# Edge codes stored once instead of in eight shifted copies, in a graph layer with experts

## The diff under test

The codes are stored once, as a flat table. A chunk read takes its offset in edges (the index stands on the last axis of a view of the table), so the eight copies, the split of an index into shift and place, and the 15 spare edges in each group's room go. The 28 tiles by counts stay; their chunks are computed without the spare. The two rows of chunk constants, which GpSimd wrote with two iotas for each run of equal chunk counts, are spread by ScalarE from short rows that GpSimd makes, and lie in other buffers than before. The chunk starts are spread after group 1 instead of group 2, the chunk reads of groups 3 and 4 come before the second addition of GpSimd to that group (the rows) instead of after it, and VectorE makes the statistics of group 3 before the search for the starts goes on. The copy of each run's start no longer waits for the code copies. Waits for the eight copies become waits for one; a few constants and small loads change place.

```diff
@@ -63,21 +63,14 @@
     return E * (math.sqrt(min(hi, N) / N) - math.sqrt(min(lo, N) / N))
 
 
-
-
-ALIGN = 16
-SHIFTS = P // ALIGN
-COPY_ROWS = -(-E // P) + 1
-
-
-def chunks_for(lo, hi, spare=0):
+def chunks_for(lo, hi):
 
 
     m = expected(lo, hi)
-    return math.ceil((m + 4 * math.sqrt(m) + spare) / P)
-
-
-GROUP_CHUNKS = [[chunks_for(t * P + q * GD, t * P + (q + 1) * GD, ALIGN - 1) for q in range(TG)] for t in range(T)]
+    return math.ceil((m + 4 * math.sqrt(m)) / P)
+
+
+GROUP_CHUNKS = [[chunks_for(t * P + q * GD, t * P + (q + 1) * GD) for q in range(TG)] for t in range(T)]
 TILE_CHUNKS = [sum(c) for c in GROUP_CHUNKS]
 TILE_COL = [sum(TILE_CHUNKS[:t]) for t in range(T + 1)]
 COUNT_COLS = TILE_COL[T]
@@ -243,7 +236,9 @@
 
         xn_table = nc.dram_tensor("xn_table", (N, 2 * D), F16).ap()
         slot_table = nc.dram_tensor("slot_table", (X * CAP, ROW), F32).ap()
-        code_table = nc.dram_tensor("code_table", (SHIFTS * COPY_ROWS, P), I32).ap()
+        code_table = nc.dram_tensor("code_table", (E,), I32).ap()
+
+        code_windows = code_table[0:E // P * P].rearrange("(n a) -> n a", a=P)
         first_table = nc.dram_tensor("first_table", (EDGE_ROWS,), F32).ap()
         start_table = nc.dram_tensor("start_table", (ROUNDS * P,), I32).ap()
         chunk_table = nc.dram_tensor("chunk_table", (3, P * PER), F32).ap()
@@ -382,8 +377,13 @@
             sums_flat[:, 3 * P * PER + k * P * PER // 2:3 * P * PER + (k + 1) * P * PER // 2].bitcast(F16).rearrange(
                 "p (k e) -> p k e", k=PER) for k in range(2))
 
-        base_row, turn_row = (gath_flat[0:1, k * P * PER:(k + 1) * P * PER] for k in range(2))
-        chunk_row = sums_flat[0:1, 0:P * PER]
+        base_row = chunk_row = stage_flat[0:1, 0:P * PER]
+        TURN_TILE = GROUPS[-3][0]
+        turn_row = res[0:1, TURN_TILE * GROW // 2:TURN_TILE * GROW // 2 + P * PER]
+        assert TURN_TILE * GROW // 2 + P * PER <= NT * GROW // 2
+
+        group_row = start_row.bitcast(F32)[:, 0:NG]
+        turn_from = sb("turn_from", [1, max(ALL_CHUNKS)])
         assert 4 * P * PER <= 4 * EN + EDGE_ROWS + 2 * ROUNDS * ROW_EDGES
         assert o <= (NT + 1) * CNT, o
 
...
@@ -496,9 +496,9 @@
                 eng.wait_ge(gather_summed, u + 1)
 
         CONSTS = 5 * 16
-        SPREAD_GROUP = 2
+        SPREAD_GROUP = 1
         CLEARS = 7
-        CHUNK_READS = {3: range(0, PER // 2), 4: range(PER // 2, PER)}
+        CHUNK_READS = {3: range(0, PER // 2 + 1), 4: range(PER // 2 + 1, PER)}
         POOL_CONSTS, IDENT_MADE, THRESHOLDS_MADE = 10, 3, 2
         block = ctx.enter_context(nc.Block())
 
@@ -514,8 +514,6 @@
                              x[g * G * P:(g + 1) * G * P, :].rearrange("(t p) d -> p t d", p=P)).then_inc(x_in[g], 16)
 
             load_x(0)
-            sp.wait_ge(last_set, 1)
-            sp.dma_start(next_first[0:EP - 1, :], edges[1:EP, 0:2]).then_inc(next_in, 16)
             load_x(1)
             sp.wait_ge(firsts_made, 1)
             sp.dma_start(first_table.rearrange("(p n) -> p n", p=EP), firsts[:, :]).then_inc(firsts_stored, 16)
@@ -523,30 +521,24 @@
             sp.wait_ge(firsts_stored, 16)
             sp.dma_start(firsts_wide, first_table.rearrange("(a n) -> a n", a=1).to_broadcast([P, EDGE_ROWS])
                          ).then_inc(firsts_in, 16)
-            sp.wait_ge(chunk_set, 1)
+            sp.wait_ge(chunk_set, 2 * len(RUNS))
             for k, row in enumerate((base_row, turn_row)):
                 sp.dma_start(chunk_table[k:k + 1, :], row).then_inc(chunk_stored, 16)
             sp.wait_ge(codes_made, 1)
+            sp.dma_start(code_table.rearrange("(p n) -> p n", p=EP), code_i.bitcast(I32)).then_inc(code_stored, 16)
             for g in range(3, 6):
                 load_x(g)
             sp.wait_ge(tail_cleared, 1)
             sp.dma_start(rows[0:LAST, NT - 1, 0:D], x[(NT - 1) * P:N, :]).then_inc(x_in[6], 16)
-
-            def store_codes(k):
-                at = (k * COPY_ROWS + 1) * P - k * ALIGN
-                sp.dma_start(code_table.rearrange("r n -> (r n)")[at:at + E].rearrange("(p n) -> p n", p=EP),
-                             code_i.bitcast(I32)).then_inc(code_stored, 16)
-
-            store_codes(0)
             sp.wait_ge(room_set, 1)
             sp.dma_start(room_table.rearrange("(a n) -> a n", a=1), room_row).then_inc(room_stored, 16)
+            sp.wait_ge(last_set, 1)
+            sp.dma_start(next_first[0:EP - 1, :], edges[1:EP, 0:2]).then_inc(next_in, 16)
             sp.wait_ge(chunk_stored, 32)
             for k, at in enumerate((chunk_base, chunk_turn)):
                 sp.dma_start(at, chunk_table[k, :].rearrange("(p k) -> p k", p=P)).then_inc(chunk_const_in, 16)
             sp.wait_ge(room_stored, 16)
             sp.dma_start(room[:, :], room_table.rearrange("(p r) -> p r", p=P)).then_inc(room_in, 16)
-            for k in range(1, 5):
-                store_codes(k)
 
             start = [sp.alloc_register("sp_start")]
 
@@ -594,21 +586,20 @@
             sp.wait_ge(starts_stored, 16)
             sp.dma_start(next_start[0:P - 1, :], start_table[1:1 + (P - 1) * ROUNDS].rearrange("(p r) -> p r", p=P - 1)
                          ).then_inc(next_start_in, 16)
-            for k in range(5, SHIFTS):
-                store_codes(k)
-            sp.wait_ge(ranges_found, 1)
-            sp.dma_start(range_table.rearrange("(p n) w -> p n w", p=EP), ranges[:, :, :]).then_inc(ranges_stored, 16)
             for g in range(2, len(GROUPS)):
                 store_xn(g)
                 store_res(g)
-                if g == SPREAD_GROUP:
-
-                    sp.wait_ge(chunk_row_made, len(RUNS) + 1)
+                if g == SPREAD_GROUP + 1:
+
+                    sp.wait_ge(chunk_row_made, len(RUNS))
                     sp.dma_start(chunk_table[2:3, :], chunk_row).then_inc(chunk_stored, 16)
                     sp.wait_ge(chunk_stored, 48)
                     sp.dma_start(chunk_in, chunk_table[2, :].rearrange("(p k) -> p k", p=P)).then_inc(chunk_in_in, 16)
                 store_rows(g)
                 if g == SPREAD_GROUP + 2:
+                    sp.wait_ge(ranges_found, 1)
+                    sp.dma_start(range_table.rearrange("(p n) w -> p n w", p=EP), ranges[:, :, :]).then_inc(ranges_stored, 16)
+                if g == SPREAD_GROUP + 3:
                     sp.wait_ge(starts_ready, 16)
                     for u in range(3):
                         gather_ixs(u, 0)
@@ -696,14 +687,13 @@
             nc.gpsimd.iota(row_found[:, 0, :], [[P, ROUNDS]], base=T * P - NG * P, channel_multiplier=P * ROUNDS,
                            allow_small_or_imprecise_dtypes=True).then_inc(pool_consts, 1)
 
-            own(nc.gpsimd.memset(gath_flat[0:1, 0:2 * P * PER], 0.0))
-            own.wait()
-            for g, n, c, at in RUNS:
-                for row, pattern, base in ((base_row, [[NT, n], [0, c]], NT * g), (turn_row, [[0, n], [P, c]], 0)):
-                    own(nc.gpsimd.iota(row[:, at:at + n * c].rearrange("p (n c) -> p n c", c=c), pattern, base=base,
-                                       channel_multiplier=0, allow_small_or_imprecise_dtypes=True))
-            own.wait()
-            nc.gpsimd.engine_nop().then_inc(chunk_set, 1)
+
+            nc.gpsimd.iota(group_row, [[NT, NG]], base=0, channel_multiplier=0,
+                           allow_small_or_imprecise_dtypes=True).then_inc(chunk_from_set, 1)
+            nc.gpsimd.iota(turn_from[:, :], [[P, max(ALL_CHUNKS)]], base=0, channel_multiplier=0,
+                           allow_small_or_imprecise_dtypes=True).then_inc(chunk_from_set, 1)
+            for row in (base_row, turn_row):
+                nc.gpsimd.memset(row[:, COUNT_COLS:P * PER], 0.0).then_inc(chunk_from_set, 1)
             own(nc.gpsimd.memset(ident[:, :], 0.0))
             own.wait()
             nc.gpsimd.affine_select(out=ident[:, :], in_=ident[:, :], compare_op=ALU.not_equal, fill=1.0, base=0,
...
@@ -753,17 +744,17 @@
                     v = res_stage[:, b, 0:n, :]
                     nc.gpsimd.tensor_tensor(v, v, b_l_sb[:, :].unsqueeze(1).to_broadcast([P, n, D]),
                                             ALU.add).then_inc(res_biased, n)
+                if g in CHUNK_READS:
+                    pool.wait_ge(code_stored, 16)
+                    pool.wait_ge(chunk_ix_made, 1)
+                    for k in CHUNK_READS[g]:
+                        nc.gpsimd.indirect_dma_start(
+                            chunk_edges[:, k, :], None, code_windows,
+                            bass.IndirectOffsetOnAxis(ap=chunk_ix[:, k:k + 1], axis=1)).then_inc(chunk_edges_in, 16)
                 pool.wait_ge(xs_ready, g + 1)
                 v = rows[:, t0:t0 + nt, 0:D]
                 nc.gpsimd.tensor_tensor(v, v, beta_sb[:, :].unsqueeze(1).to_broadcast([P, nt, D]),
                                         ALU.add).then_inc(r_biased, nt)
-                if g in CHUNK_READS:
-                    pool.wait_ge(code_stored, 16 * SHIFTS)
```

(50 more changed lines are left out.)

## The program it belongs to

```python
N, D, E = 6250, 256, 200000           # nodes, width, edges; dst is sorted, and dense at low nodes
xn = layernorm(x)
agg = segment_sum(xn[src], dst) / max(degree, 1)
f = layernorm(gelu(agg @ W_l.T + b_l + xn @ W_r.T)) * gamma + beta
x = x + f + xn
h = layernorm(x)                      # then a mixture of 8 experts, one for each token
idx, prb = argmax(softmax(h @ gate_w + gate_b)), its probability
y = (relu(h @ w1[idx] + b1[idx]) @ w2[idx] + b2[idx]) * prb     # capacity 1.25 * N / 8 per expert
x = x + y
```

## Baseline

| what | value |
|---|---|
| time, median of 3 runs (range) | 1528.39 us (1527.39 to 1531.29) |
| the profiled execution: time, span | 1535.75 us, 1534.0 us |
| busy in the span: TensorE, VectorE, GpSimd, ScalarE | 1275.1, 1007.8, 753.2, 485.9 us |
| chain that ended last, shares: TensorE, GpSimd, issue, VectorE, DMA | 47, 30, 11, 5, 4% |
| code copies stored | 8 of 781.2 KB |
| store of four tiles of res_table, 512 KB | lands after 2.6 us (median of the first 215 us) |
| 8 count matmuls (line 878) in one piece of the chain | 0.67 us |
| mean DMA rate in 0 to 215 us | 173 GB/s |

### Profiler output for the unedited kernel

One profiled execution on the slowest core, in us unless ns is written; L12 is line 12 of the kernel. 1 busy time (PEld: TensorE's weight loads), 2 busy tenths in 40 slices (PEclk: granted clock), 3 DMA queues, 4 the chain that ended last, 5 costly groups with the idle time before them and its releaser, 6 DMA issues.

```text
span 1534.0 us, 23814 instructions
## 1 busy us (share of the span) xinstructions
PE 1275.1 (83%) x8529; PEld 1016.9 (66%) x8529; DVE 1007.8 (66%) x2304; ACT 485.9 (32%) x1053; POOL 753.2 (49%) x658
## 2 busy tenths in 40 slices
PE   0364336999599999899999999982999999999995
PEld 0243225899499988788888878771567657657754
DVE  6996289999377767767676458785157346446436
ACT  0455224233133333333333355641321321231220
POOL 9553868888777877777777001343022012012112
PEclk9777768999799999999999997865999999999998
DMA  6444539323333333333333093223030230221200
GB/s 200 175 178 178 169 110 288 93 87 87 95 94 93 87 89 92 88 95 91 94 95 90 26 381 131 103 89 92 4 98 14 91 104 14 95 100 31 94 1 9
DMA packets 100151, 158.92 MB, mean 104 GB/s; under 512 B 19821, under 2 KB 77287, under 8 KB 99665
## 3 DMA queue, kind: packets, MB, share of 16 engines
q1 hardware_dynamic: 71492, 88.02, 17.3%
q0 software_dynamic: 27088, 68.62, 14.9%
q10 hardware_dynamic: 1472, 0.96, 0.3%
HBM read 106.26 MB, written 54.73 MB: 105 GB/s over the span
## 4 chain that ended last, share of the span: by engine, by line
PE 47%; POOL 30%; issue 11%; DVE 5%; DMA 4%; ACT 2%; SPq 0%; POOLq 0%; DVEq 0%; ACTq 0%
POOL gath L779 27%; PE pH L1042 14%; PE pR L1055 13%; PE pR L974 3%; PE pR L893 3%; PE pR L894 3%; PE pT L831 2%; PE pR L850 2%; PE pG L994 2%; PE pR L978 2%; DMA code_table<-sums 1%; PE pT L878 1%; DMA res_table<-gath 1%; POOL sums L764 1%; PE pH L878 1%
## 5 line engine op out<-in xcount | busy, mean ns | idle before, releaser
L779 POOL DMA_INDIRECT gath<-xn_table,stage x422 | 498.0, 1180 | 128.8 <-issue 128.5
L893 PE MATMUL pR<-res,rows 128*128 128x257 f16 x1372 | 313.9, 274 | 0.7 <-DVE sums L1504 0.7
L894 PE MATMUL pR<-res,rows 128*128 128x256 f16 x1372 | 313.8, 273 | 0.0
L817 POOL DMA_INDIRECT out_rows<-res,stage x64 | 71.6, 1119 | 397.4 <-DVE res L1727 349.5
L1453 DVE TENSOR_TENSOR rows<-key,rows 128x1568 f16<-128x1568 f16 (+1 forms) x275 | 265.4, 965 | 0.0
L1453 DVE TENSOR_TENSOR rows<-lane,rows 128x1024 f16<-128x1024 f16 (+1 forms) x275 | 188.5, 685 | 10.4 <-PE pT L878 8.5
L1162 ACT ACTIVATE rows<-pH 128x392 f16<-128x392 f32 x223 | 101.2, 495 | 247.2 <-PE pH L878 245.8
L1162 ACT ACTIVATE rows<-pT 128x392 f16<-128x392 f32 x224 | 101.9, 497 | 178.4 <-PE pT L878 178.3
L893 PEld LDWEIGHTS pR<-res,rows 128*128 128x128 f16 x1372 | 133.5, 97 | 16.8 <-issue 1.2
L894 PEld LDWEIGHTS pR<-res,rows 128*128 128x128 f16 x1372 | 133.9, 98 | 14.0
L878 PE MATMUL pH<-rows 128*128 128x196 f16 x1125 | 124.2, 252 | 19.3 <-DVE rows L1453 18.9
(11 more groups left out here) (206 smaller groups left out, 1925.8 us busy)
## 6 DMA issues: line engine op xcount, KB each, us to landing
gath<-in_L_ffn_w SPq DMA_DIRECT2D x8, 1024.0 KB, 7.4
res<-in_L_ffn_w SPq DMA_DIRECT2D x8, 1024.0 KB, 7.4
slot_table<-fill SPq DMA_DIRECT2D x1, 7930.0 KB
stage<-slot_table SPq DMA_DIRECT2D x8, 910.0 KB
gath<-xn_table,stage POOLq DMA_INDIRECT x422, 3.0
code_table<-sums SPq DMA_DIRECT2D x8, 781.2 KB
rows<-in_x SPq DMA_DIRECT2D x6, 1024.0 KB, 9.4
xn_table<-res SPq DMA_DIRECT2D x6, 1024.0 KB
```

The costliest lines, as they stand in the source:

```text
L779: nc.gpsimd.indirect_dma_start(gath[:, (j % SLOTS) * COLS + k % COLS, 0:2 * D], None, xn_table, bass.IndirectOffsetOnAxis(ap=src_ix[:, k:k ...
L817: nc.gpsimd.indirect_dma_start(out, bass.IndirectOffsetOnAxis(ap=slot_rows[b][0:n, m, TOKEN:TOKEN + 1].bitcast(I32), axis=0), final[c][0:n ...
L893: nc.tensor.matmul(pD[:, 0:CNT], of, pieces[:, h, D:D + CNT], start=first, stop=False)
L894: done = nc.tensor.matmul(pD[:, 0:D], of, pieces[:, h, 0:D], start=False, stop=last)
```

## On the chip

New time over old: 0.9894, so faster.

| | before | after |
|---|---|---|
| time, median (range) | 1529.77 us (1527.39 to 1531.29, 4 runs) | 1514.72 us (1512.59 to 1515.94, 4 runs) |
| ratio, 95% interval | | 0.9894, 0.9874 to 0.9914 |
| span of the profiled execution | 1534.0 us | 1514.2 us |
| first gather starts | 212.13 us | 206.00 us |
| last gather issued (end) | 841.1 us | 838.3 us |

The change made the kernel 15.05 us faster (median against median), not 34 us. In the two traces 14.9 us of it are there when the counting ends. They are made of 6.1 us at the first gather, of which 2.8 us are left at the last gather, and of 12.1 us behind the last gather: TensorE works 36.9 us after it before (841.1 to 877.96) and 24.8 us after (838.3 to 863.08).

A forecast was written before the change was run, and what follows sets the result against it. The prediction took the chain of GpSimd, ScalarE and copies before the gathers, then GpSimd's unbroken gather issue and TensorE's tail, as the bound. 26 us ahead of the gathers plus 8 us of counting made 34 us: 1494 us, range 1480 to 1510.

The forecast's parts named there:

- the head: Work ahead of the first gather: 26 us less, so the first gather starts near 186 instead of 212 us.
- pass through the gathers: GpSimd issues an unchanged number of gathers without a pause, so the 26 us carry through to 828 us.
- fewer chunks: Counting on TensorE: chunks fall from 2194 to 2052, 12 us of TensorE, 8 us of them after the last gather.
- a store behind the code copies: ScalarE's 14.80 us wait for the first store of res_table, queued with code copies 1 to 4: 12 us gained.
- 22 us claimed: ScalarE's two waits behind code copies: 12 us from the first, 10 us of 19.73 us from the second.
- the first of these waits: ScalarE may wait for the chunk starts, expected near 100 us, before the spread; so only 10 us counted there.
- The way to the other side: Later starts and ScalarE stopped a group sooner delay groups 2 to 6: about 1535 us; slower given 0.04.
- The reads ahead of a group's sums: Chunk reads before the sums, and one read fewer, end GpSimd's 6.89 us wait for the last sums 4 us earlier.

## Afterwards

### Why the prediction was wrong

The prediction said 1494 us: 26 us from the head (ScalarE's waits for the eight code copies gone, the chunk reads earlier) that pass through the gathers in full, and 8 us from fewer chunks behind the last gather. The direction was right; the measured gain is 15 us. The first gather was to start at 186 us and starts at 206.0 us.

**The main cause of the measured gain is the fewer chunks.** They fall from 2194 to 2052, most of them in the last tiles, and TensorE's work behind the last gather falls from 36.9 to 24.8 us, 12.1 us. With the chunks of before kept and all else of the change in place the kernel took 1531.98 us against 1531.79 (ratio 1.0004, 0.9986 to 1.0021): no gain. The chunks alone, in the kernel before, gave 9.8 us (ratio 0.9936, 0.9913 to 0.9959). The prediction had this term at 8 us, because it put 4 of the 12 us that 142 chunks cost TensorE under the gathers; the traces have all 12 behind them. It also read the rows wrongly: it let the gathers end at 828 us and the counting at 866 us, where the trace before has the last gather until 841.1 us and the last tile's sums at 877.96 us. The stretch between, 38 us in the prediction and 36.9 us in the trace, came out right only because both ends were read some 12 us too early.

**The step that failed is the head, 26 us.** It failed in three places.

- *A piece of the chain was taken for the gain from its removal.* The chain of waits before showed 14.80 us for a store behind the code copies, of which the prediction took 12. ScalarE idled only 4.70 us for it, because until 78.72 us it stood for VectorE's statistics in any case (11.98 us). The chain names the releaser that came last; a second one may lie just behind it. With one copy stored in the kernel before and all chunk reads sent to it (so that the counts are partly wrong, with the same amount of work) the kernel gained 11 us (ratio 0.9929, 0.9906 to 0.9953), half of the 22 us claimed, and ScalarE then idled 7.26 and 5.92 us for VectorE's statistics of the next groups.
- *The change put new waits where the old ones had been.* ScalarE's 4.70 and 18.63 us for the copies became 12.47 us for the starts, since the spread now stands after group 1, and 11.52 us for the statistics of group 4, which VectorE makes only after its own wait of 16.71 us for the chunk starts. With the statistics put ahead of that wait the kernel took 1503.67 us, 11 us less than the change; with the spread back after group 2, which puts that wait of VectorE's one group later too, it took 1502.76 us. So some 11 us are lost to the order. The prediction had the first of these waits, and allowed for it; the second it did not see. The way to the other side that it named, ScalarE stopped a group sooner and the groups behind it delayed, is what happened; but not by enough to make the kernel slower.
- *The reads ahead of a group's sums, put at 4 us, did not move the end of the head.* GpSimd's last wait, 6.89 us before and 4.03 us now, is for the last group's rows, which VectorE makes only when it has unpacked the chunks. The last chunk read is issued 10.1 us earlier (188.26 to 178.12 us) and the unpacking starts 10.0 us earlier, but 6.1 us of that are left at the first gather. Reading ahead puts a further addition of GpSimd behind the last read, beside the unpacking: GpSimd adds there for 13.6 us without a pause, 10.9 us before, and the first instruction of the unpacking takes 4.2 us longer. VectorE's timeline before, and then after:

```profile
190.75 8.85 DVE L1405 TENSOR_SCALAR sums<-sums 128x2304 int32<-128x2304 int32 x1 [28.86 <-DMA sums<-code_table,stage]
199.52 1.87 DVE L1406 TENSOR_SCALAR sums<-sums 128x2304 int32<-128x2304 int32 x1
```

```profile
180.78 13.03 DVE L1386 TENSOR_SCALAR sums<-sums 128x2176 int32<-128x2176 int32 x1 [23.99 <-DMA sums<-code_table,stage]
193.73 1.28 DVE L1387 TENSOR_SCALAR sums<-sums 128x2176 int32<-128x2176 int32 x1
```

In every trace with the old place of the reads this instruction took 8.6 to 8.9 us, in every one with the new place 13.0 to 13.2 us. No run moved the reads alone.

**A gain that the prediction put at nothing:** the moved constants. GpSimd no longer writes two long rows in the first 29 us, VectorE's first instructions are shorter (8.45 us before and 0.98 us after for one of them), and ScalarE reaches group 1 at 71.24 instead of 78.72 us. These 7.5 us, read from the traces and not isolated by a run, are more than the 6.1 us by which the first gather came earlier; so in the changed kernel the head's gain need not be from the copies at all.

**The pass through the gathers was not full.** The number of gathers stayed, but they took 632.3 us instead of 629.0 (and 633.3 us with the chunks of before), so of 6.1 us at the first gather 2.8 were left at the last. Why they took longer is not shown. Before there was one gather of over 6 us, after there were two:

```profile
497.72 7.08 POOL L779 DMA_INDIRECT gath<-xn_table,stage  x1 [0.30 <-issue]
```

is the one of the kernel before, and GpSimd's timeline after has

```profile
296.65 6.69 POOL L770 DMA_INDIRECT gath<-xn_table,stage  x1 [0.30 <-issue]
...
365.16 8.20 POOL L770 DMA_INDIRECT gath<-xn_table,stage  x1 [0.31 <-issue]
```

against a mean of 1.19 us.

What stays open: the fewer chunks alone (9.8 us) and the rest alone (0.0) sum to less than the whole (16.2 us by its ratio). The 6.4 us between the chunks alone and the whole are more than the two intervals, some 3 us to each side, explain. Whether the parts help each other was not tried. In the traces of these two kernels the counting ends at the same time, 863.0 and 863.1 us; the 5.0 us between their spans (1519.2 and 1514.2 us) lie behind it, where the programs are the same and the mean granted clock was 0.91 and 0.92.

### What to carry to other kernels

Before a wait is put down as gain, look for what the waiting engine would stand for next: its last wait before (here VectorE's statistics, 11.98 us) and the rest of that other engine's order of work. A step that is moved earlier on one engine also moves every wait in it ahead of the work that follows in the same order; put work that others wait for (the statistics) before a wait for a round trip through HBM (the chunk starts, 16.71 us). Where one engine issues a fixed string of transfers, the work that remains behind the last of them is the surest gain: here 12.1 of the 14.9 us that the traces show.

### What the runs showed of the hardware

In these traces an instruction of VectorE beside GpSimd's work can take many times what it takes alone, and this took microseconds here. One on 128x8 elements took 7.78 us while GpSimd added to the stored sums, and 0.17 us when it ran alone; both in the timeline of the changed kernel. Not every instruction is held up: the eight aggregations just before it, beside the same additions, took 0.64 us, as they did alone at 124.02 us.

```profile
59.82 4.63 POOL L745 TENSOR_TENSOR gath<-gath,sums 128x1024 f32<-128x1024 f32 x2
60.49 0.64 DVE L1289 BATCH_NORM_AGGREGATE mv<-bn 128x2 f32<-128x6 f32 x8
61.16 7.78 DVE L1268 TENSOR_SCALAR var<-mv 128x8 f32<-128x8 f32 x1
64.42 4.49 POOL L756 TENSOR_TENSOR rows<-rows,sums 128x2048 f32<-128x2048 f32 x1
...
124.69 0.17 DVE L1268 TENSOR_SCALAR var<-mv 128x8 f32<-128x8 f32 x1
```

An instruction on 125x1600 elements took 8.45 us beside GpSimd's iotas, in the kernel before, and 0.98 us without them. One on 128x2176 elements, in the changed kernel, took 13.03 us beside GpSimd's additions, and the next one of the same shape 1.28 us behind them.

The other way round, the gather of 8.20 us at 365.16 us fell into a stretch in which VectorE wrote one-hots without a gap, and ended where a gap came:

```profile
365.83 0.42 DVE L1455 TENSOR_TENSOR onehot<-lane,rows 128x512 f16<-128x512 f16 x1
366.16 0.69 DVE L1434 TENSOR_TENSOR rows<-lane,rows 128x1024 f16<-128x1024 f16 x1
366.77 0.97 DVE L1434 TENSOR_TENSOR rows<-key,rows 128x1568 f16<-128x1568 f16 x1
...
371.56 0.97 DVE L1434 TENSOR_TENSOR rows<-key,rows 128x1568 f16<-128x1568 f16 x1
373.66 0.94 POOL L770 DMA_INDIRECT gath<-xn_table,stage  x1 [0.30 <-issue]
```

The Trainium skill, page "SBUF — State Buffer", section "SBUF: two separate sides", says that the two engines share a pair of ports under an exclusive lock, and that a DMA which GpSimd issues can starve while VectorE runs in a fast mode. These rows agree with it in kind; that the lock is the cause of the 8.20 us was not isolated by a run.
